# Attention values of two steps done together behind every even step, maxima dealt by pairs of steps

## The chip, the cores and the metric

The kernel runs on one core of a Trainium2 chip. The metric is the device time of the whole kernel in microseconds, the median of several runs. TensorE is called PE below (PEld its weight loads), VectorE DVE, ScalarE ACT, GpSimd POOL, SyncE SP.

## What is computed

The input x is 2 sequences of 2048 tokens with 1024 features, all in float32. One attention layer with 32 query heads and 8 key/value heads of width 32 and a block-wise feed-forward layer follow each other, each with a residual and a layer norm:

```python
qkv = x @ w_qkv.T + b_qkv
q, k, v = jnp.split(qkv, [q_dim, q_dim + kv_dim], axis=-1)
...
q = apply_rope(q, 0)
k = apply_rope(k, 0)
...
scores = jnp.einsum('bhqd,bhkd->bhqk', q, k) / math.sqrt(HEAD_DIM)
scores = jnp.where(causal[None, None, :, :], scores, jnp.float32(-1e+20))
attn = jax.nn.softmax(scores, axis=-1)
out = jnp.einsum('bhqk,bhkd->bhqd', attn, v)
...
x = _layernorm(x + _L0_attn_ref(x, L0_attn_w_qkv, L0_attn_b_qkv, L0_attn_w_o, L0_attn_b_o), axis=-1)
x = _layernorm(x + _L0_ffn_ref(x, L0_ffn_up, L0_ffn_down, L0_ffn_perm), axis=-1)
```

## The kernel before

Four stages follow each other: the projection with the rotation (to about 571 us), attention (571 to 2632 us), the output projection with the first norm, and the feed-forward layer with the second. The diff touches attention alone.

**Head groups, chunks, steps.** One key/value head of one sequence and its four query heads are a head group; there are 16, numbered p. The queries of a group are cut in four chunks c of 512, the keys in tiles kt of 128. A step is one chunk with one key tile, for all four heads; because of the causal mask, chunk c has 4(c+1) steps, so a group has 40 steps and attention 640, numbered x. Within a group, chunks begin at steps 0, 4, 12 and 24. The last four steps of a chunk are diagonal: their widths are 512, 384, 256 and 128 columns, and POOL sets the masked corner to zero. All other steps are 512 wide.

**What PE does in turn x.** It computes four scores, one per head (`scores`, tile ps_s, three banks, 98 rows by 128 columns of weights). ACT makes exponentials of them (tile probs, a ring of five steps). Between the scores PE computes maxima (`unit`, tile ps_m, four banks): products of queries and keys of later work, about 20 steps ahead, of which DVE takes the row maximum. The diagonal ones are reduced together with the mask (L737), the others by a plain reduction (L741). A chunk's maxima end with one more reduction on DVE (L748), and PE turns the result (`rows`, a transpose, L807), from where it goes as two more rows beside the queries. After the scores, PE computes the values of step x - 2 (`values`, tile ps_o: four matmuls, each with 32 columns of weights into a quarter of the partitions of one bank; the product is accumulated over a chunk). In even turns the sums of a pair follow (`pair_sums`, tile ps_m): POOL has added the exponentials of two steps (tile pairs), and PE sums them over the keys with weights of ones; DVE adds the result to l_sb. At a chunk's end ACT copies ps_o to SBUF, after the exponentials of the odd step two turns on (`copy_o`).

**The order** is written out in program order for each engine; semaphores connect them. A score n waits until exponential n - 3 is done, a maximum or a pair sum until the one four turns of ps_m before it is used, values until the exponentials of their step and, on the diagonal, POOL's mask are done, and the first values of a chunk until the copy of the last chunk's output is done.

**The deal.** How many maxima stand beside a step is set ahead: `columns_beside` gives each step a weight, the columns that PE streams in its turn apart from maxima, and `units_before` deals the loads of the maxima in proportion to the running sum of these weights, 20 steps (LEAD) ahead. For the first group, whose maxima have no work before them, a rule of its own is used.

Of the kernel before, what the change touches and what calls it, by code (L numbers as in the profile page):

```python
# [38 lines left out]
CH = 512  # L39
# [306 lines left out]
GRP = H // KV  # L346
# [3 lines left out]
TOTAL = NQ * NSTEP  # L350
# [7 lines left out]
LEAD = 20  # L358
LAG = 2
SUM_LAG = 4  # L360


MAXIMA = [(j, t, g) for c in range(CPB) for t in range(c * TPC, (c + 1) * TPC) for j in range(GRP) for g in range(c + 1)]
# [21 lines left out]
def width_of(step):  # L385
    c, kt = STEPS[step % NSTEP]
    return CH - max(kt * P - c * CH, 0)


def columns_beside(step):  # L390


    sums = 0 if step % 2 == 1 else width_of(step - SUM_LAG)
    return GRP * (width_of(step) + width_of(step - LAG) + sums)


def load_of(unit):
# [11 lines left out]
for turn in range(NSTEP):  # L409
    BESIDE.append(BESIDE[-1] + columns_beside((turn + LEAD) % NSTEP))  # L410
# [31 lines left out]
def units_at(x):  # L442

    return range(FIRST[x], FIRST[x + 1]) if x < TOTAL else range(0)


def turns():


    turn, units, pairs = 0, [], {}  # L450
    for x in range(-1, TOTAL + SUM_LAG):
        for n in range(EARLY) if x < 0 else units_at(x):
            units.append(turn)
            turn += 1
        if 0 < x - SUM_LAG + 1 < TOTAL and (x - SUM_LAG + 1) % 2 == 1:
            pairs[x - SUM_LAG + 1] = turn
            turn += 1
# [3 lines left out]
def step_of_rows(p, c):  # L461

    n = UNITS.index((p, ("rows", c)))
    return next((x for x in range(TOTAL) if FIRST[x] <= n < FIRST[x + 1]), -1)
# [5 lines left out]
def place(x):  # L470
    p, step = divmod(x, NSTEP)
    c, kt = STEPS[step]
    return p, c, kt, max(kt * P - c * CH, 0)


def ends_chunk(x):
    return 0 <= x < TOTAL and x % NSTEP + 1 in CHUNK_END
# [17 lines left out]
def attend(nc, qk_halves, v_keys, identity, w_o, perm, count, wo_hi, wo_lo, att_o, att_l, inv_parts, places):  # L495
    with ExitStack() as ctx:
        def sb(name, shape, dt):
            return ctx.enter_context(nc.sbuf_tensor(name, shape, dt))
# [18 lines left out]
        sums = sb("sums", [P, CH], F32)  # L517
# [41 lines left out]
        def diagonals_to(x):  # L559

            p, step = divmod(x, NSTEP)
            return p * NDIAG + sum(kt * P >= c * CH for c, kt in STEPS[:step + 1])

        @block.sync
        def _(sp):
# [20 lines left out]
            def store_o(x):  # L586
                p, c, _, _ = place(x)
                b, g = divmod(p, KV)
                n = p * CPB + c
                sp.wait_ge(o_copied, n + 1)  # L590
                sp.dma_start(att_o[b, g * GRP:(g + 1) * GRP, :, c * CH:(c + 1) * CH].rearrange("h d t -> (h d) t"),
                             o_sb[:, n % 2, :]).then_inc(o_stored[n % 2], DMA)

            def store_l(x):
                p, c, _, _ = place(x)
                b, g = divmod(p, KV)
                n = p * CPB + c
                sp.wait_ge(m_used, SUMS_TURN[x] + 1 + MB)
                sp.dma_start(att_l[b, g * GRP:(g + 1) * GRP, c * CH:(c + 1) * CH], l_sb[0:P:HD, n % 2, :]).then_inc(l_stored[n % 2], DMA)
# [16 lines left out]
            rows_at = {step_of_rows(q, c): (q, c) for q in range(NQ) for c in range(CPB) if step_of_rows(q, c) >= 0}  # L616
            for x in range(TOTAL + SUM_LAG + 1):
                p, step = divmod(x, NSTEP)
# [9 lines left out]
                if ends_chunk(x - LAG - 1):  # L628
                    store_o(x - LAG - 1)
                if ends_chunk(x - SUM_LAG - 1):  # L630
                    store_l(x - SUM_LAG - 1)
# [50 lines left out]
        def _(pool):  # L682
# [17 lines left out]
            def add_pair(x):  # L700

                _, c, kt, off = place(x)
                first = place(x - 1)[3]
                pool.wait_ge(exp_done, GRP * (x + 1))
                if kt * P >= c * CH:
                    pool.wait_ge(masked, diagonals_to(x))
                if x >= 5:
                    pool.wait_ge(m_ready, SUMS_TURN[x - 4] + 1)
                if first < off:
                    pool.tensor_copy(pairs[:, x // 2 % 2, :, first:off], probs[:, (x - 1) % RING, :, first:off])  # L710
                for i in range(2):
                    heads = slice(2 * i, 2 * i + 2)
                    pool.tensor_tensor(pairs[:, x // 2 % 2, heads, off:CH], probs[:, (x - 1) % RING, heads, off:CH],  # L713
                                       probs[:, x % RING, heads, off:CH], ALU.add).then_inc(added, 1)
# [82 lines left out]
        @block.tensor  # L797
        def _(pe):
            def unit(n):
                p, one = UNITS[n]  # L800
                bank = UNIT_TURN[n] % MB
                pe.wait_ge(m_used, UNIT_TURN[n] + 1)
                if one[0] == "rows":
                    if n < EARLY:
                        pe.wait_ge(ident_in, DMA)
                    pe.wait_ge(max_found, p * CPB + one[1] + 1)
                    pe.transpose(ps_m[0:GRP * TPC, bank, 0:P], neg_max[:, :, :].rearrange("p j t -> p (j t)"),  # L807
                                 ident[:, :]).then_inc(m_ready, 1)
                else:
                    j, t, g = one  # L810
                    c = t // TPC
                    if (j, t % TPC, g) == (0, 0, 0):
                        pe.wait_ge(q_loaded[c], (p + 1) * Q_LOADS * DMA)
                        if c == 0:
                            pe.wait_ge(kv_loaded[p % 2], (p // 2 + 1) * KV_LOADS * DMA)
                    w = min(CH, (t + 1) * P - g * CH)
                    pe.matmul(ps_m[:, bank, 0:w], q_st[0:ROWS, c, j, t % TPC * P:(t % TPC + 1) * P],  # L817
                              k_st[0:ROWS, p % 2, g * CH:g * CH + w], start=True, stop=True).then_inc(m_ready, 1)

            def scores(x, j):  # L820
                p, c, kt, off = place(x)
                n = x * GRP + j
                if j == 0 and kt == 0:
                    pe.wait_ge(rows_loaded, (p * CPB + c + 1) * ROW_LOADS * DMA)
                if n >= SB:
                    pe.wait_ge(exp_done, n - SB + 1)
                pe.matmul(ps_s[:, n % SB, off:CH], k_st[0:ROWS + 2, p % 2, kt * P:(kt + 1) * P],  # L827
                          q_st[0:ROWS + 2, c, j, off:CH], start=True, stop=True).then_inc(s_ready, 1)

            def values(x):  # L830
                p, c, kt, off = place(x)
                if kt == 0 and x:
                    pe.wait_ge(o_copied, p * CPB + c)
                pe.wait_ge(exp_done, GRP * (x + 1))
                if kt * P >= c * CH:
                    pe.wait_ge(masked, diagonals_to(x))
                for j in range(GRP):
                    ins = pe.matmul(ps_o[j * HD:(j + 1) * HD, off:CH], v_st[:, p % 2, kt, :], probs[:, x % RING, j, off:CH],  # L838
                                    start=(kt == 0), stop=ends_chunk(x), skip_group_check=True)
                ins.then_inc(pv_done, 1)  # L840

            def pair_sums(x):
                off, turn = place(x - 1)[3], SUMS_TURN[x]
                pe.wait_ge(m_used, turn + 1)
                pe.wait_ge(added, 2 * (x // 2 + 1))
                for j in range(GRP):
                    ins = pe.matmul(ps_m[j * HD:(j + 1) * HD, turn % MB, off:CH], ones[:, :], pairs[:, x // 2 % 2, j, off:CH],  # L847
                                    start=True, stop=True, skip_group_check=True)
                ins.then_inc(m_ready, 1)

            pe.wait_ge(ones_ready, 1)
            pe.wait_ge(causal_ready, 3)
            for n in range(EARLY):
                unit(n)
            for x in range(TOTAL + SUM_LAG):
                ns = units_at(x)
                done = 0
                for j in range(GRP if x < TOTAL else 0):
                    scores(x, j)
                    upto = -(-len(ns) * (j + 1) // GRP)  # L860
                    for n in ns[done:upto]:
                        unit(n)
                    done = upto
                if 0 <= x - LAG < TOTAL:
                    values(x - LAG)
                if x - SUM_LAG + 1 in SUMS_TURN:
                    pair_sums(x - SUM_LAG + 1)

# [698 lines left out]
```

## Time and profile before

| | us |
|---|---|
| median of 3 runs | 3363.02 |
| lowest, highest | 3359.39, 3370.1 |
| the profiled execution: its own time | 3365.32 |
| its span (first to last instruction) | 3363.6 |
| attention in it | about 571 to 2632 |

The span is what all shares and rows refer to. Weight loads and matmuls overlap, and the ends of matmuls are modelled, so the distance from one start to the next tells more than a duration.

### The profile page before, as it was taken

Reading aid. Unit: us, or ns where it says so; the run is one execution under the profiler, and the core shown is the slowest. Engines: PE = TensorE matmul, PEld = TensorE weight load, DVE = VectorE, ACT = ScalarE, POOL = GpSimd, SP = SyncE. Lnnn points to the kernel's source line nnn. Section 1 sums busy time; section 2 is a strip of 40 time slices with the busy share of each in tenths; the row PEclk is TensorE's granted clock in tenths of the full one; section 3 lists DMA queues with packets and bytes.
Section 4 is the critical chain, followed back from the end, with each engine's and each line's share of the span. In section 5 each row is a group of like instructions: output and inputs, shape, how many; then the busy total and the mean of one; then the engine's idle time right before and its main releaser. Section 6 shows DMA issues by size and latency. Waiting matters only on the chain. (4 is left out here: it accounts for less than half of the span.)

```text
span 3363.6 us, 51147 instructions
## 1 busy us (share of the span) xinstructions
PE 3231.5 (96%) x18554; PEld 1944.8 (58%) x18554; DVE 2320.0 (69%) x4766; ACT 1601.9 (48%) x3017; POOL 2085.5 (62%) x1455
## 2 busy tenths in 40 slices
PE   8999996999999999999999999999999899996996
PEld 6888885555555555555555555555553588873442
DVE  4323223888888888888888888888886466653886
ACT  3111110456666656666666656666666222114874
POOL 2444443477777777777777777777777345553776
PEclk9999997899999999999999999999999899998998
DMA  5443444010110110110110110110111434323231
GB/s 173 142 131 118 128 118 129 30 49 30 52 50 28 52 52 27 52 52 27 52 52 27 51 52 27 52 52 27 52 30 48 147 143 155 120 85 138 101 126 75
DMA packets 158587, 256.65 MB, mean 76 GB/s; under 512 B 46624, under 2 KB 55072, under 8 KB 156544
## 3 DMA queue, kind: packets, MB, share of 16 engines
q1 hardware_dynamic: 147840, 219.81, 21.4%
q0 software_dynamic: 10496, 33.57, 2.6%
q8 instruction: 149, 2.44, 0.3%
q14 instruction: 102, 0.84, 0.1%
HBM read 153.71 MB, written 98.57 MB: 75 GB/s over the span
## 5 line engine op out<-in xcount | busy, mean ns | idle before, releaser
L663 ACT ACTIVATE probs<-ps_s 128x512 f32<-128x512 f32 (+3 forms) x2560 | 1196.8, 542 | 848.1 <-PE ps_s L827 686.3
L713 POOL TENSOR_TENSOR pairs<-probs 128x1024 f32<-128x1024 f32 (+2 forms) x640 | 1231.5, 1944 | 440.1 <-ACT probs L663 392.0
L741 DVE TENSOR_REDUCE part_max<-ps_m 128x1 f32<-128x512 f32 x1536 | 1000.3, 684 | 82.0 <-PE ps_m L817 81.7
L827 PE MATMUL ps_s<-q_st,k_st 98*128 98x512 f32 (+3 forms) x2560 | 990.6, 400 | 10.5 <-ACT probs L663 6.5
L817 PE MATMUL ps_m<-k_st,q_st 96*128 96x512 f32 (+3 forms) x2560 | 908.5, 378 | 24.7 <-DMA q_st<-qk_halves 21.4
L827 PEld LDWEIGHTS ps_s<-q_st,k_st 98*128 98x128 f32 x2560 | 485.8, 190 | 561.4 <-ACT probs L663 258.1
L838 PE MATMUL ps_o<-probs,v_st 128*32 128x512 f32 (+3 forms) x5120 | 604.6, 544 | 1.9 <-POOL probs L697 1.9
L737 DVE CUSTOM_DVE_ANT_0 ps_m<-ps_m,causal 128x128 f32<-128x128 f32 (+3 forms) x1024 | 496.0, 498 | 128.8 <-PE ps_m L817 126.1
L817 PEld LDWEIGHTS ps_m<-k_st,q_st 96*128 96x128 f32 x2560 | 492.5, 194 | 112.5 <-issue 21.6
L847 PE MATMUL ps_m<-pairs,ones 128*32 128x512 f32 (+1 forms) x2560 | 307.3, 552 | 1.0 <-POOL pairs L713 1.0
L291 DVE SCALAR_TENSOR_TENSOR prod<-ps_qk,bqk,trig 128x512 f32<-128x512 f32 x160 | 109.0, 743 | 265.8 <-PE ps_qk L323 153.4
L323 PE MATMUL ps_qk<-x_hi,w_hi 128*128 128x512 f32 x640 | 251.2, 393 | 15.4 <-DVE x_lo L266 9.1
L774 DVE TENSOR_TENSOR l_sb<-ps_m,l_sb 128x512 f32<-128x512 f32 (+1 forms) x256 | 159.9, 625 | 143.7 <-PE ps_m L847 143.5
L235 ACT ACTIVATE halves<-prod 128x1024 fp32r<-128x1024 f32 x40 | 42.4, 1061 | 451.7 <-DMA qk_halves<-halves 288.2
L323 PE MATMUL ps_qk<-x_lo,w_hi 128*128 128x512 f32 x640 | 250.8, 392 | 0.0
L323 PE MATMUL ps_qk<-x_hi,w_lo 128*128 128x512 f32 x640 | 250.3, 391 | 0.0
L697 POOL TENSOR_SCALAR_AFFINE_SELECT probs<-probs 128x512 f32<-128x512 f32 x256 | 161.3, 641 | 131.5 <-ACT probs L663 131.5
L1257 PE MATMUL ps<-a_hi,wo_hi 128*128 128x512 f32 x512 | 206.4, 403 | 1.5 <-DVE a_lo L1202 1.5
L245 POOL TENSOR_TENSOR prod<-prod 128x512 f32<-128x512 f32 x40 | 76.2, 1905 | 207.7 <-DVE prod L291 207.7
L838 PEld LDWEIGHTS ps_o<-probs,v_st 128*32 128x32 f32 x5120 | 101.5, 108 | 174.2 <-ACT probs L663 129.1
L1257 PE MATMUL ps<-a_hi,wo_lo 128*128 128x512 f32 x512 | 200.9, 392 | 0.0
L1257 PE MATMUL ps<-a_lo,wo_hi 128*128 128x512 f32 x512 | 200.9, 392 | 0.0
(111 smaller groups left out, 3466.3 us busy)
## 6 DMA issues: line engine op xcount, KB each, us to landing
qk_halves<-halves SPq DMA_DIRECT2D x160, 256.0 KB
q_st<-qk_halves SPq DMA_DIRECT2D x64, 512.0 KB, 4.8
q_st<-qk_halves SPq DMA_DIRECT2D x64, 256.0 KB, 3.4
att_o<-o_sb SPq DMA_DIRECT2D x64, 256.0 KB, 2.4
z<-x_chunks SPq DMA_DIRECT2D x8, 2048.0 KB, 13.9
x_in<-x_chunks SPq DMA_DIRECT2D x7, 2048.0 KB, 12.0
first<-att_o SPq DMA_DIRECT2D x7, 2048.0 KB, 8.6
x<-x SPq DMA_DIRECT2D x24, 512.0 KB, 6.8
```

Of the source, the lines that this page charges most:

```text
L323: ins = pe.matmul(ps_qk[:, j % 2 if u == 0 else (j + QK_PAIRS) % 2, part, :], w[:, k, cols], x[:, u, k, :], start=(i == 0), stop=(i == len ...
L663: act.activation(probs[:, x % RING, j, off:CH], ps_s[:, n % SB, off:CH], ACT.Exp, scale=HD ** -0.5).then_inc(exp_done, 1)
L697: pool.affine_select(out=diagonal, in_=diagonal, compare_op=ALU.is_ge, fill=0.0, base=0, pattern=[[0, GRP], [1, P]], channel_multiplier=-1 ...
L713: pool.tensor_tensor(pairs[:, x // 2 % 2, heads, off:CH], probs[:, (x - 1) % RING, heads, off:CH], probs[:, x % RING, heads, off:CH], ALU. ...
L737: dve.tensor_tensor_reduce(ps_m[:, bank, 0:w], ps_m[:, bank, 0:w], causal[:, CH - w:CH], 1.0, LOWEST, ALU.add, ALU.max, part_max[:, j, t, ...
L741: dve.tensor_reduce(part_max[:, j, t, g:g + 1], ps_m[:, bank, 0:w], AX.X, ALU.max).then_inc(m_used, 1)
L774: dve.tensor_tensor(total, ps_m[:, turn % MB, off:CH], total, ALU.add).then_inc(m_used, 1)
L817: pe.matmul(ps_m[:, bank, 0:w], q_st[0:ROWS, c, j, t % TPC * P:(t % TPC + 1) * P], k_st[0:ROWS, p % 2, g * CH:g * CH + w], start=True, sto ...
L827: pe.matmul(ps_s[:, n % SB, off:CH], k_st[0:ROWS + 2, p % 2, kt * P:(kt + 1) * P], q_st[0:ROWS + 2, c, j, off:CH], start=True, stop=True). ...
L838: ins = pe.matmul(ps_o[j * HD:(j + 1) * HD, off:CH], v_st[:, p % 2, kt, :], probs[:, x % RING, j, off:CH], start=(kt == 0), stop=ends_chun ...
L847: ins = pe.matmul(ps_m[j * HD:(j + 1) * HD, turn % MB, off:CH], ones[:, :], pairs[:, x // 2 % 2, j, off:CH], start=True, stop=True, skip_g ...
L1257: ins = pe.matmul(ps[:, m % 4, :], w[:, k, m * P:(m + 1) * P], a[:, k, :], start=(k == 0 and i == 0), stop=(k == KT - 1 and i == 2))
```

## The change

The values of steps x - 2 and x - 1 are both computed in the even turn x, and none in odd turns. The weights of the deal are now those of a pair, the odd step and the even one after it: both get the same weight, the columns of both steps' scores, of both values and of the pair sums, and a fixed addition of 4 x 512 columns.

```diff
--- before.py
+++ after.py
@@ -358,6 +358,7 @@
 LEAD = 20
 LAG = 2
 SUM_LAG = 4
+CHANGES = 4 * CH
 
 
 MAXIMA = [(j, t, g) for c in range(CPB) for t in range(c * TPC, (c + 1) * TPC) for j in range(GRP) for g in range(c + 1)]
@@ -390,8 +391,10 @@
 def columns_beside(step):
 
 
-    sums = 0 if step % 2 == 1 else width_of(step - SUM_LAG)
-    return GRP * (width_of(step) + width_of(step - LAG) + sums)
+    even = step + step % 2
+    two = [width_of(even - 1), width_of(even)]
+    behind = [width_of(even - LAG), width_of(even - LAG + 1), width_of(even - SUM_LAG)]
+    return GRP * sum(two + behind) + CHANGES
 
 
 def load_of(unit):
@@ -861,8 +864,10 @@
                     for n in ns[done:upto]:
                         unit(n)
                     done = upto
-                if 0 <= x - LAG < TOTAL:
-                    values(x - LAG)
+                if x % 2 == 0:
+                    for y in (x - LAG, x - LAG + 1):
+                        if 0 <= y < TOTAL:
+                            values(y)
                 if x - SUM_LAG + 1 in SUMS_TURN:
                     pair_sums(x - SUM_LAG + 1)
```

Two places of PE's order show it. In the order's rows ps_s are scores, ps_m<-k_st,q_st maxima, ps_o values, ps_m<-pairs,ones pair sums and ps_m<-ident,neg_max the transpose.

The first is the end of turn 43 and turn 44, that is steps 3 and 4 of group 1, where a chunk ends. Before:

```order
L827 MATMUL ps_s<-q_st,k_st 128x128
L838 MATMUL ps_o<-probs,v_st 32x384 x4
L827 MATMUL ps_s<-q_st,k_st 128x512
L817 MATMUL ps_m<-k_st,q_st 128x512 x2
L827 MATMUL ps_s<-q_st,k_st 128x512
L817 MATMUL ps_m<-k_st,q_st 128x128
L827 MATMUL ps_s<-q_st,k_st 128x512
L817 MATMUL ps_m<-k_st,q_st 128x512
L827 MATMUL ps_s<-q_st,k_st 128x512
L807 MATMUL ps_m<-ident,neg_max 16x128
L838 MATMUL ps_o<-probs,v_st 32x256 x4
L847 MATMUL ps_m<-pairs,ones 32x512 x4
```

And of the changed kernel:

```order
L830 MATMUL ps_s<-q_st,k_st 128x128
L830 MATMUL ps_s<-q_st,k_st 128x512
L820 MATMUL ps_m<-k_st,q_st 128x512
L830 MATMUL ps_s<-q_st,k_st 128x512
L820 MATMUL ps_m<-k_st,q_st 128x512
L830 MATMUL ps_s<-q_st,k_st 128x512
L820 MATMUL ps_m<-k_st,q_st 128x512
L830 MATMUL ps_s<-q_st,k_st 128x512
L820 MATMUL ps_m<-k_st,q_st 128x128
L841 MATMUL ps_o<-probs,v_st 32x256 x4
L841 MATMUL ps_o<-probs,v_st 32x128 x4
L850 MATMUL ps_m<-pairs,ones 32x512 x4
```

The values between turns 43 and 44 (384 columns) are gone from there, turn 44 follows turn 43 without a break, and behind it stand the values of the 256-column and of the 128-column step; the transpose has moved to the next turn.

The second is turn 60, step 20 of group 1, where the next group's maxima begin. Before, from the values of turn 59 on:

```order
L838 MATMUL ps_o<-probs,v_st 32x512 x4
L827 MATMUL ps_s<-q_st,k_st 128x512
L817 MATMUL ps_m<-k_st,q_st 128x128 x3
L827 MATMUL ps_s<-q_st,k_st 128x512
L817 MATMUL ps_m<-k_st,q_st 128x128
L817 MATMUL ps_m<-k_st,q_st 128x256
L827 MATMUL ps_s<-q_st,k_st 128x512
L807 MATMUL ps_m<-ident,neg_max 16x128
L817 MATMUL ps_m<-k_st,q_st 128x256
L827 MATMUL ps_s<-q_st,k_st 128x512
L817 MATMUL ps_m<-k_st,q_st 128x256 x2
L838 MATMUL ps_o<-probs,v_st 32x512 x4
```

And of the changed kernel, from the last maximum of turn 59 on:

```order
L820 MATMUL ps_m<-k_st,q_st 128x512
L830 MATMUL ps_s<-q_st,k_st 128x512
L820 MATMUL ps_m<-k_st,q_st 128x128 x2
L830 MATMUL ps_s<-q_st,k_st 128x512
L820 MATMUL ps_m<-k_st,q_st 128x128 x2
L830 MATMUL ps_s<-q_st,k_st 128x512
L820 MATMUL ps_m<-k_st,q_st 128x256
L810 MATMUL ps_m<-ident,neg_max 16x128
L830 MATMUL ps_s<-q_st,k_st 128x512
L820 MATMUL ps_m<-k_st,q_st 128x256
L841 MATMUL ps_o<-probs,v_st 32x512 x8
L850 MATMUL ps_m<-pairs,ones 32x512 x4
```

No values stand ahead of turn 60 any more, its maxima are seven instead of nine (turn 59 has five instead of four), and two values of 512 columns with the pair sums close it.

Over one group the maxima and transposes per turn, from turn 40 on, were 4, 2, 3, 2, 5, 3, 5, 4, 5, 3, 5, 2, 4, 3, 4, 4, 5, 3, 5, 4, 9, 3, 4, 2, 6, 3, 5, 4, 5, 4, 4, 4, 7, 4, 6, 4, 5, 4, 4, 2 and are 3, 3, 3, 2, 4, 5, 4, 5, 4, 4, 4, 3, 3, 4, 4, 4, 4, 4, 4, 5, 7, 4, 4, 2, 4, 6, 5, 4, 4, 5, 4, 4, 6, 5, 5, 4, 5, 3, 4, 3.

## Rows read from the trace of the kernel before

**Rows 1.** The page: busy us of each engine over the span (share) xinstructions.

```profile
PE 3231.5 (96%) x18554; PEld 1944.8 (58%) x18554; DVE 2320.0 (69%) x4766; ACT 1601.9 (48%) x3017; POOL 2085.5 (62%) x1455
```

**Rows 2.** Stretches: length, busy PE, PEld, DVE, ACT, POOL (x), PE clock, DMA share, GB/s.

```profile
571.00:740.00 169.00, 163.86 (x862) 90.06 (x863) 145.86 (x390) 79.13 (x163) 97.46 (x70) 0.86 0.15 40
740.00:2500.00 1760.00, 1758.05 (x11252) 919.41 (x11254) 1449.02 (x3586) 1063.77 (x2296) 1273.94 (x895) 1.00 0.15 44
2500.00:2632.00 132.00, 120.61 (x756) 53.39 (x748) 81.52 (x137) 83.42 (x174) 97.85 (x69) 0.96 0.17 55
```

**Rows 3.** Groups, 740 to 2500: busy, mean ns | idle before, what ended it.

```profile
L741 DVE TENSOR_REDUCE part_max<-ps_m 128x1 f32<-128x512 f32 x1346 | 876.6, 684 | 75.7 <-PE ps_m L817 75.7
```

**Rows 4.** Timeline of PE: start, us, engine, line, op, out<-in, count [idle before].

```profile
1515.73 1.07 PE L838 MATMUL ps_o<-probs,v_st 128*32 128x512 f32 x8
1516.73 0.50 PE L827 MATMUL ps_s<-q_st,k_st 98*128 98x512 f32 x1
1517.07 0.63 PE L817 MATMUL ps_m<-k_st,q_st 96*128 96x512 f32 x2
1517.54 0.40 PE L827 MATMUL ps_s<-q_st,k_st 98*128 98x512 f32 x1
1517.77 0.28 PE L817 MATMUL ps_m<-k_st,q_st 96*128 96x256 f32 x1
1518.59 0.39 PE L817 MATMUL ps_m<-k_st,q_st 96*128 96x512 f32 x1
1518.91 1.06 PE L838 MATMUL ps_o<-probs,v_st 128*32 128x512 f32 x8
1519.79 1.04 PE L847 MATMUL ps_m<-pairs,ones 128*32 128x512 f32 x8
```

**Rows 5.** Timeline of PE's weight loads, same place.

```profile
1519.37 0.13 PEld L847 LDWEIGHTS ps_m<-pairs,ones 128*32 128x32 f32 x4 [0.30 <-DVE part_max L737]
```

**Rows 6.** Timeline of PE, DVE and ACT after a pair sum.

```profile
1507.97 0.50 PE L827 MATMUL ps_s<-q_st,k_st 98*128 98x512 f32 x1
1508.11 0.69 DVE L771 COPY l_sb<-ps_m 128x512 f32<-128x512 f32 x1 [0.28 <-PE ps_m L847]
1508.59 2.06 ACT L663 ACTIVATE probs<-ps_s 128x512 f32<-128x512 f32 x4 [1.32 <-PE ps_s L827]
```

**Rows 7.** Timeline of ACT and PE at the output's copy.

```profile
1510.52 0.63 ACT L671 ACTIVATE o_sb<-ps_o 128x512 f32<-128x512 f32 x1
1511.55 0.22 PE L817 MATMUL ps_m<-k_st,q_st 96*128 96x128 f32 x1
1511.69 0.50 PE L827 MATMUL ps_s<-q_st,k_st 98*128 98x512 f32 x1
```

**Rows 8.** Timeline of DVE and PE at turn 300 (step 20).

```profile
1552.88 1.89 DVE L741 TENSOR_REDUCE part_max<-ps_m 128x1 f32<-128x512 f32 x3
1555.17 0.50 PE L827 MATMUL ps_s<-q_st,k_st 98*128 98x512 f32 x1
1556.50 0.30 DVE L737 CUSTOM_DVE_ANT_0 ps_m<-ps_m,causal 128x128 f32<-128x128 f32 x1 [0.23 <-issue]
1558.11 1.07 PE L838 MATMUL ps_o<-probs,v_st 128*32 128x512 f32 x8
```

**Rows 9.** Timeline at the end of a chunk of one group.

```profile
1499.54 0.51 ACT L663 ACTIVATE probs<-ps_s 128x384 f32<-128x384 f32 x1
1500.12 0.64 POOL L697 TENSOR_SCALAR_AFFINE_SELECT probs<-probs 128x512 f32<-128x512 f32 x1 [2.39 <-ACT probs L663]
1501.18 1.07 PE L838 MATMUL ps_o<-probs,v_st 128*32 128x512 f32 x8
1505.01 1.23 POOL L697 TENSOR_SCALAR_AFFINE_SELECT probs<-probs 128x512 f32<-128x512 f32 x2
1506.54 0.64 PE L838 MATMUL ps_o<-probs,v_st 128*32 128x256 f32 x8
```

## The prediction

> **What bounds the kernel now.** I read the page's busy shares first: the reader sees PE busy 96% of the span and no other engine over 69% [rows 1]. Because these are averages over four stages, I then read busy time by stretch. The attention stage is everything the diff touches; its fourteen middle head groups (740 to 2500 us) hold PE busy for 1758 of 1760 us at a granted clock of 1.00 (the 2.4 GHz level), with DVE at 1449 (82%), POOL 1274 (72%) and ACT 1064 (60%) [rows 2]. So a head group takes 1760 / 14 = 125.7 us, and PE sets it. The groups of instructions say that the others wait for PE: ACT's exponentials for the scores (547.5 us), DVE's maxima for PE (75.7 us) [rows 3].
>
> "Busy" is not yet "at its peak", so I read PE's own timeline and took distances from start to start. A 512-column maximum follows a score after 0.23, and two maxima and the next score stand 0.47 / 2 = 0.235 apart; that is what an undisturbed single-pass matmul costs. Around values there are three surcharges [rows 4]: maximum to values takes 0.32 instead of 0.235 (+0.09); values to the next score takes 1.00 where values to pair sums takes 0.88 (+0.12); and the first score after values is followed after 0.34 instead of 0.23 (+0.10). One leave-and-return between 128-column matmuls and the four 32-column ones costs **0.31 us**. Rows are rounded to 0.01, so 0.28 to 0.34.
>
> How much is stall today? Widths count in proportion (a 128-column score or maximum costs 0.06). A head group has scores worth 136 full ones (4 x (28 + 4 x 1.5)) and as many maxima: 272 x 0.235 = 63.9. Values are worth 34 groups, 0.03 apiece fixed and the rest by width: 30.2. Pair sums are worth 18, 15.5. Forty trips cost 12.4. Together 122.0, so 3.7 us of the 125.7 are waits inside PE's busy time. The largest are at a step with nine maxima, where scores to values take 2.94 against 1.9 undisturbed [rows 8], and after each chunk's copy of the output on ACT, where a maximum of 128 columns is followed by its score after 0.14 instead of 0.06 [rows 7].
>
> **What the change does, part by part.**
>
> *Trips removed.* Values of the odd step leave their own turn and stand behind those of the even one, so 40 trips per head group become 20: 20 x 0.31 = **-6.2 us per head group**. The number of matmuls is unchanged. What values cost among themselves is read from their neighbour: values followed by pair sums, the same shape of matmul, take 0.88, which is four passes of 512 columns and 0.03 [rows 4]. The weights of those pair sums load at 1519.37, 0.42 before their first matmul, while the values still run [rows 5]. I therefore charge nothing for values behind values.
> The Trainium skill's page "TensorE: Matmul & The Clock Gate" (Part 3, what overlaps and what doesn't) speaks against this: a weight load runs beside matmuls in flight only when it goes to another row group. Values of both steps use all rows, so by that rule each of the 320 joints would expose loads of 0.13 and take back 42 us. The trace disagrees: the load at 1519.37 is hidden although the row group is the same.
>
> *Longer bursts.* Between two blocks of values PE now runs eight scores and about eight maxima at a stretch, where it ran four and four. Scores have three banks, maxima four, and two bounds tell whether PE waits in a burst.
> ACT: its first exponential starts 0.62 after the first score, and four take 2.06, so 0.60 for one plus 0.49 from one to the next [rows 6]. Score 8 needs exponential 5: 0.62 + 0.60 + 4 x 0.49 + 0.1 = 3.3. Undisturbed it comes at 0.10 + 14 x 0.235 = 3.4 with seven maxima ahead of it. Just free. In the pair after a chunk's end ACT also copies the output between the two steps' exponentials, 0.48 of its time (0.63 long, [rows 7]); then the bound is 3.8, and with narrow maxima PE arrives at 3.2 to 3.3. Three such pairs: about 0.45 each.
> DVE: the addition of the pair sums starts 0.14 into the burst and holds it until 0.78 [rows 6]; full maxima follow 0.60 apart (three in 1.89, one 0.68) [rows 3, 8]. Maximum k needs maximum k-4. With eight: the last needs the fourth, 0.78 + 4 x 0.60 + 0.1 = 3.3, and PE reaches it at 3.6. Free. With the mix of steps 19 and 20 (now 5 + 7 maxima and a transpose; before 4 + 9): the fifth maximum with its final reduction is done at 4.1, PE would want the ninth at 3.4, and two more such waits follow; burst 5.1 against 3.75, 1.4 of stall, where rows 8 show 1.0. The even dealing takes two maxima away there, and the missing break between the steps takes back more. The same sum gives 0.9 for steps 31 and 32, 0.6 for 25 and 26.
>
> *POOL's masks.* Values of the odd step come one step earlier, and behind a diagonal they need POOL's mask. At a chunk's end the two late masks start at 1505.01 and take 1.23, that is 6.2 after the exponentials of the 384-column step ended at 1500.05 [rows 9]. Their values begin at 1506.54 and three microseconds later: 0.9 of slack for the first. After the change the values (256 and 128 columns) stand at one place. From the same exponentials PE runs the rest of a burst (0.4 to 0.8), two values and a pair sum (2.1 in the first chunk, 2.5 elsewhere) and a burst of 2.5 to 2.7: 5.3 in the first chunk against 5.6 for the first mask, 5.8 to 6.0 in the others. So 0.1 to 0.5 per chunk, in part over waits already counted: 0.3 per head group.
>
> *Sum.* Stalls after: 1.4 + 0.9 + 0.6 + 3 x 0.45 + 0.3 + 1.1 (seven small ones of 0.1 to 0.3) = 5.7 against 3.7 today, +2.0. Net -4.2 per head group, 14 x 4.2 = 59 us. The first head group (571 to 740) has six maxima per step and DVE busy 146 of 169; the last (2500 to 2632) has no maxima in its second half [rows 2], where ACT at 0.49 per score is slower than PE: I give both together -1 (0 to -6). Total -60 from the profiled execution's 3365.3, which lies 2.3 above the median of the runs: **3304**.
>
> **Bounds.** If no stall grows: 14 x 6.2 + 5 = -92, 3273. If stalls grow by twice what I worked out: 14 x 2.2 = -31, 3334.
>
> **The rivals.**
> *Gain in full* (0.13): ACT and DVE absorb the longer bursts. For it: 18% and 40% idle time. Against: three and four banks, filled within a burst. 3273.
> *The joint costs a weight load* (0.05): four loads of 0.13 exposed at each of 320 joints [rows 5] take back 42 us: 3346. By the row, where such loads are hidden, it is unlikely.
> It is what the rule of the Trainium skill's page "TensorE: Matmul & The Clock Gate", cited above, would do in this kernel.
> *Slower: bursts starve* (0.08). Place: the second half of each burst. The four banks give DVE 2.4 us of work while two values and a pair sum keep PE 2.7, so DVE idles in each pair; if handing a bank over costs more than my 0.1, each pair loses. The point: 0.31 per pair, plus today's share. At 0.38 of extra stall in each of the 280 pairs the middle stretch loses 0.07 x 280 = 20 us: 3385. For it: three of twenty pairs already pass the point by my sums. Against: full pairs have 0.1 to 0.3 of room.
> *No change* (0.04): stalls grow by just 6 us per head group, or the surcharges only move to another place. 3360.
> The Trainium skill's page "Perfetto Trace Analysis", Optimization Strategy, says that a repeating gap on the engine to be saturated can mean too few buffers. The waits of rows 7 and 8 agree in kind, and this is where the rival that starves would show.
>
> **How the numbers follow.** My forecast 0.70; it spans 3285 to 3335. The range that holds 8 in 10 takes in the full gain and the weight-load rival's near side: 3268 to 3342. About 0.3% (10 us) is what a measurement of this kernel tells from none. Faster: 0.70 + 0.13 + 0.05 = 0.88; same 0.04; slower 0.08.
>
> **What the profile after would show.** PE's timeline: values x16 (or two x8, 0.88 apart) only at even steps, and 320 fewer surcharges; a head group of 121.5 us. Values to values at 0.88 proves the joint free; 1.0 would prove the rival. PE's waits at steps 19 and 20 over 1 us; PE's score after the ACT copy late by half a microsecond. DVE's share in the middle stretch up from 82% to 85%. Stages before 571 us and after attention unchanged to 2 us. Wrong would make me: many pairs with a wait of 0.3 in the second half of the burst, values that wait for POOL at every chunk's end by over 1 us, or a granted clock under 1.00 in the middle stretch.

## The result and the profile after

The changed kernel takes 3357.26 us (median of 10 runs, 3349.06 to 3358.73) against 3364.79 us of the kernel before beside it (10 runs, 3358.68 to 3370.71). The ratio is 0.9975, with a 95% interval of 0.9964 to 0.9985: faster, but by a quarter of a per cent, where 1.8% was forecast. 3304 was predicted and 3357 lies outside 3268 to 3342.

The page of the changed kernel, its busy shares and the granted clock:

```profile
PE 3206.7 (96%) x18554; PEld 1968.4 (59%) x18554; DVE 2284.8 (68%) x4766; ACT 1585.6 (47%) x3017; POOL 2080.4 (62%) x1455
PEclk9999998899999999999999999999999899998998
```

The busy shares look as before [rows 1]. Then the stretches, as in [rows 2] (length, then busy time of PE, PEld, DVE, ACT and POOL, PE's clock, DMA share, GB/s), first with attention's head, middle and tail and what follows it, then the fourteen middle head groups exactly:

```profile
571.00:740.00 169.00, 162.83 (x865) 87.60 (x864) 144.56 (x390) 80.76 (x166) 97.97 (x71) 0.89 0.14 40
740.00:2488.00 1748.00, 1729.61 (x11261) 942.61 (x11264) 1420.29 (x3586) 1048.57 (x2298) 1271.54 (x896) 0.99 0.15 44
2488.00:2620.00 132.00, 122.32 (x742) 54.47 (x734) 76.91 (x136) 80.73 (x171) 94.56 (x67) 0.94 0.17 56
2620.00:3348.00 728.00, 656.04 (x3002) 426.04 (x3002) 464.79 (x439) 290.91 (x321) 393.18 (x296) 0.95 0.34 123
```

```profile
738.00:2486.00 1748.00, 1729.61 (x11258) 942.18 (x11256) 1420.29 (x3586) 1048.28 (x2296) 1271.40 (x895) 0.99 0.15 44
```

Fourteen head groups take 1748 us where they took 1760: 124.9 each and not 125.7, and not the 121.5 of the forecast. Two things in the row are new: PE is busy 1730 of 1748 us, so there are now visible gaps, and its clock is 0.99 instead of 1.00. The other stretches differ by 3 us together. (The profiled execution of the changed kernel took 3349.94 us, one of the two fastest of the ten; its rows so show 15.4 us of gain, twice the 7.5 of the medians.) So nearly all of the missing gain is in the middle stretch.

The trips (each leave-and-return between the 128-column matmuls and the 32-column ones) are saved, and that step can be read directly. PE's timeline at a pair of full steps, turns 298 and 299 (columns as in [rows 4]):

```profile
1540.40 0.39 PE L830 MATMUL ps_s<-q_st,k_st 98*128 98x512 f32 x1
1540.63 0.39 PE L820 MATMUL ps_m<-k_st,q_st 96*128 96x512 f32 x1
1540.95 1.93 PE L841 MATMUL ps_o<-probs,v_st 128*32 128x512 f32 x16
1542.69 1.04 PE L850 MATMUL ps_m<-pairs,ones 128*32 128x512 f32 x8
1543.66 0.50 PE L830 MATMUL ps_s<-q_st,k_st 98*128 98x512 f32 x1
1544.00 0.63 PE L820 MATMUL ps_m<-k_st,q_st 96*128 96x512 f32 x2
```

Two blocks of values take 1542.69 - 1540.95 = 1.74 us, 0.87 each: values behind values cost what values ahead of pair sums cost (0.88 in [rows 4]), and the joint is free. The surcharges stand once per pair where they stood twice: 0.32 before the values, 0.97 for the pair sums, 0.34 after the first score. With 20 trips less, a head group without any wait would take 122.0 - 6.2 = 115.8 us. It takes 124.9. So **9.1 us of a head group are waits or slow matmuls, against 3.7 before**: that is where the gain went.

Over the fourteen groups I summed, turn by turn, how much the distances on PE's timeline exceed the undisturbed ones. The largest entries, as means per head group (before, after): turns of step 20, 0.8 and 1.8; step 32, 0.6 and 1.2; steps 2, 6 and 14 together, 0.5 and 1.6; steps 25 and 26, 0.3 and 0.7; steps 10 and 11, 0.3 and 0.6; steps 3 and 23, 0.3 and 0.6. Here is step 20 in one head group, turn 300, the place of [rows 8]:

```profile
1545.88 0.39 PE L830 MATMUL ps_s<-q_st,k_st 98*128 98x512 f32 x1
1546.11 0.22 PE L820 MATMUL ps_m<-k_st,q_st 96*128 96x128 f32 x1
1546.54 0.33 PE L820 MATMUL ps_m<-k_st,q_st 96*128 96x128 f32 x1 [0.21 <-DVE part_max L744]
1546.71 0.45 PE L830 MATMUL ps_s<-q_st,k_st 98*128 98x512 f32 x1
1547.14 0.33 PE L820 MATMUL ps_m<-k_st,q_st 96*128 96x128 f32 x1
1547.80 0.33 PE L820 MATMUL ps_m<-k_st,q_st 96*128 96x128 f32 x1 [0.34 <-DVE part_max L740]
1547.97 0.45 PE L830 MATMUL ps_s<-q_st,k_st 98*128 98x512 f32 x1
1548.36 0.38 PE L820 MATMUL ps_m<-k_st,q_st 96*128 96x256 f32 x1
1548.94 0.28 PE L810 MATMUL ps_m<-ident,neg_max 128*16 128x128 f32 x1 [0.20 <-DVE part_max L740]
1548.97 0.48 PE L830 MATMUL ps_s<-q_st,k_st 98*128 98x512 f32 x1
1549.29 0.28 PE L820 MATMUL ps_m<-k_st,q_st 96*128 96x256 f32 x1
1549.51 3.56 PE L841 MATMUL ps_o<-probs,v_st 128*32 128x512 f32 x16
```

The narrow maxima, undisturbed 0.06 apart, come after 0.43 (1546.11 to 1546.54) and 0.66 (1547.14 to 1547.80), because DVE has not released a bank. From the first score to the values it takes 3.63, where [rows 8] show 2.94 with two maxima more. This head group was the slowest here before and is among the slowest now: in most of the fourteen the same stretch took 2.60 and takes 3.29. The gaps of 0.21 and 0.34 are the same in all fourteen. And the values then take 1552.82 - 1549.51 = 3.31 for the two blocks, almost twice 1.74. The stretches say why:

```profile
1545.90:1549.40 3.50, 2.75 (x12) 1.54 (x10) 3.24 (x14) 2.28 (x5) 2.85 (x2) 1.00 0.01 2
1549.50:1552.80 3.30, 3.30 (x17) 0.81 (x20) 1.07 (x6) 0.59 (x1) 2.34 (x2) 0.52 0.02 5
```

And the first of them in the kernel before, where its step 20 stands at 1555.20:

```profile
1555.20:1558.10 2.90, 2.87 (x17) 1.80 (x13) 2.37 (x15) 1.96 (x4) 2.90 (x2) 1.00 0.01 3
```

In the wait PE is busy 2.75 of 3.5 us and DVE 3.24; in the 3.3 us after it the granted clock is 0.52, which is the lower of its two levels, 1.2 GHz, for almost all of the stretch. Before, the stretch of the same step kept 1.00, and PE had hardly a gap (2.87 of 2.90 busy). The fall happens in 8 of the 14 head groups of the profiled run, always here, and costs about 1.6 us each, 0.9 per head group on average. In the next head group, for comparison, the same values run at the upper level (1.74 apart):

```profile
1675.08 1.92 PE L841 MATMUL ps_o<-probs,v_st 128*32 128x512 f32 x16
1676.82 1.04 PE L850 MATMUL ps_m<-pairs,ones 128*32 128x512 f32 x8
```

The Trainium skill describes this kind of loss in "TensorE: Matmul & The Clock Gate", A second HAM failure mode: short idle times between groups of matmuls while PSUM banks are cycled, and a clock that goes down and up. This trace agrees in kind: the gaps are of 0.20 to 0.34 us, in the cycling of ps_m's four banks, and the lower level follows them in 8 of 14 cases.

The third new wait is at a chunk's first pair. ACT and PE in turn 294 (step 14), the place that answers to [rows 7]:

```profile
1526.25 0.63 ACT L674 ACTIVATE o_sb<-ps_o 128x512 f32<-128x512 f32 x1
1526.73 2.12 ACT L666 ACTIVATE probs<-ps_s 128x512 f32<-128x512 f32 x4
1526.79 0.39 PE L820 MATMUL ps_m<-k_st,q_st 96*128 96x512 f32 x1
1527.43 0.50 PE L830 MATMUL ps_s<-q_st,k_st 98*128 98x512 f32 x1 [0.25 <-ACT probs L666]
1527.77 0.40 PE L820 MATMUL ps_m<-k_st,q_st 96*128 96x512 f32 x1
1528.10 1.92 PE L841 MATMUL ps_o<-probs,v_st 128*32 128x512 f32 x16
```

ACT copies the output at 1526.25 between the exponentials of the two steps; the next four start at 1526.73. PE's maximum at 1526.79 is followed by its score only at 1527.43, 0.64 later instead of 0.24.

Two groups of DVE's lines in the middle stretch; the first is to be compared with [rows 3], the second is the addition of the pair sums:

```profile
L744 DVE TENSOR_REDUCE part_max<-ps_m 128x1 f32<-128x512 f32 x1345 | 869.2, 682 | 7.1 <-PE ps_m L820 5.9
L777 DVE TENSOR_TENSOR l_sb<-ps_m,l_sb 128x512 f32<-128x512 f32 x224 | 139.9, 625 | 243.2 <-PE ps_m L850 243.2
```

DVE's maxima hardly wait for PE any more (5.9 us in this stretch where it was 75.7): its queue is kept full within a burst. It idles until the pair sums are there instead: 243.2 us ahead of their additions, where it was 97.5.

### The profile page after: what moved, and what is told of

Same layout as the page of the kernel before. It is cut to its first block and busy times, and to the rows that moved or that the text cites. A ratio compares the mean times of both kernels' runs of the same rounds, so it can differ in the third digit from the quotient of the medians.

```text
span 3348.2 us, 51147 instructions
## 1 busy us (share of the span) xinstructions
PE 3206.7 (96%) x18554; PEld 1968.4 (59%) x18554; DVE 2284.8 (68%) x4766; ACT 1585.6 (47%) x3017; POOL 2080.4 (62%) x1455
## 5 line engine op out<-in xcount | busy, mean ns | idle before, releaser
L666 ACT ACTIVATE probs<-ps_s 128x512 f32<-128x512 f32 (+3 forms) x2560 | 1179.4, 548 | 852.7 <-PE ps_s L830 803.8
L830 PE MATMUL ps_s<-q_st,k_st 98*128 98x512 f32 (+3 forms) x2560 | 973.4, 393 | 13.6 <-ACT probs L666 8.0
L820 PE MATMUL ps_m<-k_st,q_st 96*128 96x512 f32 (+3 forms) x2560 | 943.2, 384 | 34.5 <-DMA q_st<-qk_halves 19.6
L841 PE MATMUL ps_o<-probs,v_st 128*32 128x512 f32 (+3 forms) x5120 | 551.6, 549 | 1.1 <-POOL probs L700 1.1
L841 PEld LDWEIGHTS ps_o<-probs,v_st 128*32 128x32 f32 x5120 | 135.5, 110 | 253.6 <-issue 120.9
```

The source lines that it names most:

```text
L666: act.activation(probs[:, x % RING, j, off:CH], ps_s[:, n % SB, off:CH], ACT.Exp, scale=HD ** -0.5).then_inc(exp_done, 1)
```

## The experiments

**Theory A.** The trips are saved as forecast. The longer bursts take most of it back: in them PE waits for ACT (the copy in their middle, three score banks) and for DVE (four banks, most at steps 20 and 32), and behind the longest wait PE's clock drops. A burst is a stretch of 128-column matmuls between two trips. **Rival B.** The deal of maxima is what loses, and the order of values would pay in full. Further rivals belong to single runs. For all kernels the tables and rows speak of the middle fourteen head groups; "rest" is a group's time less the undisturbed sum (122.0 with 40 trips, 115.8 with 20, 116.4 with 22).

| kernel | median us | ratio to before, 95% | head group | rest |
|---|---|---|---|---|
| kernel before | 3364.8 | 1 | 125.7 | 3.7 |
| changed kernel | 3357.3 | 0.9975 (0.9964 to 0.9985) | 124.9 | 9.1 |
| values_only | 3378.6 | 1.0040 (1.0025 to 1.0055) | 126.3 | 10.5 |
| deal_only | 3349.3 | 0.9957 (0.9943 to 0.9972) | 124.6 | 2.6 |
| copy_early | 3326.7 | 0.9889 (0.9870 to 0.9908) | 122.9 | 7.1 |
| dve_loads | 3334.6 | 0.9909 (0.9892 to 0.9926) | 123.6 | 7.8 |
| copy_loads | 3326.5 | 0.9892 (0.9875 to 0.9908) | 122.8 | 7.0 |
| sums_odd | 3355.2 | 0.9973 (0.9964 to 0.9983) | 125.4 | 3.4 |
| banks43 | 3477.5 | 1.0336 (1.0319 to 1.0353) | 132.6 | 16.8 |
| deal_loads_single | 3358.6 | 0.9986 (0.9976 to 0.9996) | 125.3 | 3.3 |
| break_only | 3324.1 | 0.9880 (0.9863 to 0.9897) | 122.6 | 6.2 |
| copy_break | 3306.9 | 0.9827 (0.9811 to 0.9843) | 121.5 | 5.1 |

### The two parts of the change, alone

values_only has the values of two steps together and the old deal:

```diff
-    even = step + step % 2
-    two = [width_of(even - 1), width_of(even)]
-    behind = [width_of(even - LAG), width_of(even - LAG + 1), width_of(even - SUM_LAG)]
-    return GRP * sum(two + behind) + CHANGES
+    sums = 0 if step % 2 == 1 else width_of(step - SUM_LAG)
+    return GRP * (width_of(step) + width_of(step - LAG) + sums)
```

> Edit: the values of two steps together as in the changed kernel, but the maxima dealt as before (each step by its own columns, nine beside step 20). Theory A (the trips away from 128-column matmuls are saved, 6.2 us per head group, and longer bursts take it back as waits for ACT and DVE and, at step 20, as a lower granted clock): step 20 waits longer than in the changed kernel, its clock drops at least as often, 3355 to 3375 us. Rival B (the move pays in full and the new deal loses it): 3300 to 3335 us.

It took 3378.6 us, a little above theory A's range. Its middle stretch (columns as before):

```profile
738.00:2507.00 1769.00, 1747.47 (x11260) 943.25 (x11259) 1434.06 (x3588) 1047.89 (x2298) 1272.17 (x896) 1.00 0.15 43
```

1769 / 14 = 126.3 us per head group, slower than before although 20 trips are saved. The wait at step 20 is 1.7 us and not longer than in the changed kernel, so that part of the expectation missed. The clock dropped once and not eight times, so that part missed too, although the wait ahead of it is as long. All other waits grew by about 2.3 us per head group, 1.5 of them at steps 24, 26, 32 and 34, which had 6, 5, 7 and 6 maxima. Rival B is out: the order of values alone does not pay at all.

deal_only has the new deal, and values in each turn:

```diff
-                if x % 2 == 0:
-                    for y in (x - LAG, x - LAG + 1):
-                        if 0 <= y < TOTAL:
-                            values(y)
+                if 0 <= x - LAG < TOTAL:
+                    values(x - LAG)
```

> Edit: the new deal of maxima by pairs, but values in every turn as before. Theory A: waits of about 3.0 to 3.5 us per head group as before, clock 1.00 in the middle stretch, 3355 to 3366 us. Rival B (the new deal is what loses): 3375 us or more.

It took 3349.3 us, below the range: faster than the changed kernel.

```profile
733.00:2478.00 1745.00, 1744.79 (x11258) 914.66 (x11257) 1447.06 (x3585) 1063.85 (x2296) 1274.32 (x896) 1.00 0.16 44
```

The waits fell from 3.7 to 2.6 us per head group (step 20 from 0.8 to 0.6, step 32 from 0.6 to 0.4) and PE is busy 1744.8 of 1745. So the gain of the change is that of its deal; the values' part, on top of the deal, costs 6 us by the ratios and 8 by the medians (the two intervals overlap a little).

### Where the waits come from

sums_odd keeps the two values together and puts the pair sums into the odd turn:

```diff
-SUM_LAG = 4
+SUM_LAG = 5
...
-    behind = [width_of(even - LAG), width_of(even - LAG + 1), width_of(even - SUM_LAG)]
+    behind = [width_of(even - LAG), width_of(even - LAG + 1), width_of(even - 4)]
```

> Edit to the changed kernel: the sums of a pair are computed in the odd turn (one turn later), so the two values still stand together but each pair of turns again leaves the 128-column matmuls twice and no burst is longer than one turn. Theory A: the waits of long bursts go (to 3.5 us per head group or less) and 20 trips of 0.31 come back (+6.2), together 124.5 to 126.5 us per head group and 3350 to 3372 us. Rival (the waits come from where the values stand, the ring and the masks, not from the bursts' length): waits stay near 8 and the kernel is at 3420 us or more.

It took 3355.2 us:

```profile
735.00:2490.00 1755.00, 1746.47 (x11257) 916.38 (x11255) 1423.80 (x3585) 1070.18 (x2296) 1274.88 (x896) 1.00 0.15 44
```

125.4 us per head group, with 40 trips again and only 3.4 of waits: theory A's numbers. With each burst one turn long, the values standing together as in the changed kernel, 5.7 of the 9.1 us are gone and the trips are back. So the burst's length makes most of it, not the place of the values. At step 20 the wait fell only from 1.8 to 1.2, where deal_only, with the same maxima, has 0.6; there this edit puts DVE's addition of the pair sums right ahead of the narrow maxima, and PE waits for it:

```profile
1547.99 0.33 PE L820 MATMUL ps_m<-k_st,q_st 96*128 96x128 f32 x1
1548.84 0.33 PE L820 MATMUL ps_m<-k_st,q_st 96*128 96x128 f32 x1 [0.52 <-DVE l_sb L777]
```

PE stood still for 0.5 us there in all fourteen groups, and the clock did not drop once.

banks43 gives a bank of the maxima to the scores:

```diff
-SB, MB = 3, 4
+SB, MB = 4, 3
```

> Edit to the changed kernel: scores have four banks of PSUM and maxima three, instead of three and four. Theory A (bursts wait for banks): the waits behind ACT's copy in turns 2, 6 and 14 fall below 0.3 each, and those for DVE at steps 20, 25 and 32 grow by more than 1 us each, full pairs too get waits; in sum slower than the changed kernel, 3370 to 3440 us. Rival (DVE's banks are no limit, only its speed is): 3340 to 3357 us.

It took 3477.5 us, more than theory A expected:

```profile
751.00:2607.00 1856.00, 1833.84 (x11256) 917.37 (x11256) 1422.77 (x3584) 1082.91 (x2295) 1272.45 (x896) 0.99 0.14 41
```

The rest grows to 16.8 us per head group, and the clock dropped 12 times. Three maxima in flight are too few: waits grew by 0.2 to 0.7 us in most pairs, full ones too, although DVE is busy only 1423 of 1856 us. So in those pairs the banks and not DVE's speed are the limit. Two parts missed. The waits at steps 20, 25 and 32 grew by about 0.4 us each and not by more than 1. And the waits behind ACT's copy became 0.45, 0.44 and 0.41 us and not less than 0.3; perhaps DVE's waits in the same turns hide what the fourth score bank gave. At step 20 itself the first score stands 3.3 us ahead of the values in eight of fourteen groups, as with four banks, and in that stretch DVE has hardly a pause:

```profile
1211.40:1214.70 3.30, 2.75 (x14) 1.57 (x12) 2.97 (x14) 2.25 (x5) 2.77 (x2) 1.00 0.00 0
```

DVE is busy 2.97 of 3.30 us. There its own work is the limit, and the number of banks is not. "Perfetto Trace Analysis" of the Trainium skill (Optimization Strategy) says that a gap which repeats can mean too few buffers; this run agrees, except at step 20.

### The copy of the output

copy_early moves the copy ahead by one turn:

```diff
-                if ends_chunk(x - LAG):
-                    copy_o(x - LAG)
+                if ends_chunk(x - 1):
+                    copy_o(x - 1)
```

> Edit to the changed kernel: ACT copies a chunk's output one turn earlier, right after the exponentials of the even turn in which its last values are computed, when PE is busy with values and pair sums and ACT has nothing to do. Theory A: the waits in turns 2, 6 and 14 (0.56, 0.50 and 0.55 us in the changed kernel) fall below 0.2 each, 1.1 to 1.3 us per head group, 3338 to 3345 us. Rival (three score banks alone make these waits, the copy only stands beside them): no change, 3353 to 3360 us.

It took 3326.7 us, 31 below the changed kernel, more than expected. ACT and PE at the same chunk's end as above:

```profile
1509.49 1.04 PE L850 MATMUL ps_m<-pairs,ones 128*32 128x512 f32 x8
1509.74 0.60 ACT L674 ACTIVATE o_sb<-ps_o 128x512 f32<-128x512 f32 x1
1511.08 4.03 ACT L666 ACTIVATE probs<-ps_s 128x512 f32<-128x512 f32 x8 [0.75 <-PE ps_s L830]
1513.77 0.42 PE L830 MATMUL ps_s<-q_st,k_st 98*128 98x512 f32 x1
1514.03 0.40 PE L820 MATMUL ps_m<-k_st,q_st 96*128 96x512 f32 x1
1514.36 1.92 PE L841 MATMUL ps_o<-probs,v_st 128*32 128x512 f32 x16
```

The copy (1509.74) lies beside the pair sums, where ACT had nothing to do; eight exponentials then follow without a break (4.03), and the maximum after the last score comes 0.26 behind it, the values 0.33 behind that: no wait. The waits at steps 2, 6 and 14 fell from 0.56, 0.50 and 0.55 to 0.15, 0.22 and 0.06: 1.2 us per head group, 17 us in all, as expected but for the 0.22, which was to be under 0.2. Another 11 come from the clock: it dropped once in the middle stretch and not eight times. (The two profiled executions differ by 25 us and their middle stretches by 27, the medians by 31.) The wait at step 20 had not changed (1.8 us), and in one head group its stretches read:

```profile
1532.10:1535.70 3.60, 2.85 (x12) 1.54 (x10) 3.34 (x15) 2.33 (x5) 2.89 (x2) 1.00 0.01 2
1535.70:1538.40 2.70, 2.70 (x26) 0.68 (x24) 1.13 (x6) 0.60 (x1) 2.40 (x2) 1.00 0.02 4
```

PE is busy 2.85 of 3.6 us, as in the changed kernel, and the clock stays at 1.00. So the wait stood ahead of every one of the eight drops, but alone it does not decide one: in the changed kernel the other six groups have the same gaps, and so have thirteen groups here that kept the clock. What else decides, these runs do not tell, and so they do not show either that the earlier copy is what keeps the clock up.

### DVE's work and the deal

dve_loads deals maxima by what DVE takes for them:

```diff
-    diagonal = g == t * P // CH
-    return min(CH, (t + 1) * P - g * CH) + (224 if diagonal else 144)
+    last = (j, t % TPC, g) == (GRP - 1, TPC - 1, t // TPC)
+    return min(CH, (t + 1) * P - g * CH) + 70 + (790 if last else 0)
```

> Edit to the changed kernel: the deal counts a maximum as what DVE took for it in the trace (its width and 70 columns, and 790 more for a chunk's last one, for the final reduction and the transposed rows). The pair of steps 19 and 20 then has 4.8 us of DVE work and not 5.4. Theory A: the wait at step 20 (1.84 us and 0.88 in its values) falls below 1.3 in sum, the granted clock stays 1.00 there, 3335 to 3348 us. Rival (the waits only move to other pairs, the number of maxima counts, of which step 20 now has nine): 3352 to 3362 us.

It took 3334.6 us, just below the range. Step 20 waits 1.3 us and not 1.8, the clock never dropped. But steps 2, 24 and 36 wait more (0.8, 0.75, 0.3), so without the clock's 0.9 the gain is 0.3 us per head group: the waits did move, as the rival said. That the clock held is as theory A expected, but it held in copy_early too, with the wait unchanged, so the shorter wait is not shown to be the reason.

copy_loads has both edits.

> Edit to the changed kernel: both edits of copy_early (the output copied one turn earlier) and dve_loads (maxima dealt by what DVE takes). Theory A (two separate waits of long bursts): the gains add, head groups of 122.3 us against 122.9 and 123.6, 3312 to 3320 us. Rival (both gains are the same thing, the lower clock at step 20, which one of them is enough to lift): no better than copy_early, 3324 to 3330 us.

It took 3326.5 us, the same as copy_early. The rival is right here: what dve_loads had won was nearly all clock, and copy_early had that already.

deal_loads_single puts this deal on values in every turn, so it differs from deal_only by `load_of` alone.

> Edit to the kernel before: values in every turn as there, and the maxima dealt by pairs and by what DVE takes (the deal of dve_loads). Theory A (the deal helps short bursts too, but the 40 trips stay at 12.4 us per head group): waits of 1.5 to 2.5 us, head groups of 123.7 to 124.6 us, 3333 to 3350 us, so slower than copy_loads. Rival (with a good deal the order of values is worth nothing): equal to copy_loads within 0.2%.

It took 3358.6 us, 9 more than deal_only and above the range; this deal is worse than the change's for short bursts (nine maxima at step 20 instead of seven; steps 2, 5, 20 and 32 wait about 0.2 us more each). That it is slower than copy_loads by 32 us, with 3.3 us of rest and 40 trips, is as expected.

### Trips where they help

In the pairs of turns with the longest waits, the wait costs more than a trip. break_only and copy_break let values stand apart in two of twenty pairs (19 and 20, 31 and 32), on the changed kernel and on copy_early; in these two pairs each turn computes the values of the step just before it:

```diff
-                if x % 2 == 0:
-                    for y in (x - LAG, x - LAG + 1):
-                        if 0 <= y < TOTAL:
-                            values(y)
+                apart = (x + x % 2) % NSTEP in (20, 32)
+                for y in (x - 1,) if apart else (x - LAG, x - LAG + 1) if x % 2 == 0 else ():
+                    if 0 <= y < TOTAL:
+                        values(y)
```

> Edit to the changed kernel: in two of the twenty pairs of turns of a head group, those with the most work for DVE (19 and 20, 31 and 32), the two values stand apart again, one behind each turn. Theory A: two trips come back (+0.6 us per head group), the wait at step 20 falls from 2.7 us (with its slow values) to under 1, that at step 32 from 1.15 to under 0.6, and the granted clock stays 1.00 in the whole middle stretch: 123.2 us per head group, 3332 to 3340 us. Rival (the wait at step 20 is the final reduction and the transposed rows, which a break can't help): 3355 to 3366 us.

It took 3324.1 us, 33 below the changed kernel and below the range. PE at turn 300 again, from the first score to the values and the pair sums:

```profile
1531.02 0.50 PE L830 MATMUL ps_s<-q_st,k_st 98*128 98x512 f32 x1
1533.56 1.06 PE L841 MATMUL ps_o<-probs,v_st 128*32 128x512 f32 x8
1534.44 1.04 PE L850 MATMUL ps_m<-pairs,ones 128*32 128x512 f32 x8
```

2.54 us for the turn up to the values, where it was 3.63 in the same head group; the values take 0.88, at the upper clock. Its stretch:

```profile
735.00:2451.00 1716.00, 1709.67 (x11257) 935.23 (x11256) 1422.32 (x3586) 1047.41 (x2296) 1271.79 (x895) 1.00 0.16 45
```

The waits fell by 1.25 (step 20) and 0.8 (step 32), the clock gave back 0.9, two trips cost 0.6: 2.3 us per head group, as the table shows.

> Edit to copy_early (output copied one turn earlier): the values of turns 19 and 20, 31 and 32 stand apart again. Theory A: the waits at steps 20 and 32 fall from 1.82 and 1.15 us to 0.7 and 0.5 and cost two trips of 0.31, so 121.5 to 121.9 us per head group, 3302 to 3312 us. Rival (waits only move behind the break): 3324 to 3330 us as copy_early.

```profile
740.00:2441.00 1701.00, 1700.22 (x11258) 933.93 (x11257) 1422.40 (x3586) 1057.56 (x2296) 1273.40 (x895) 1.00 0.16 45
```

1701 / 14 = 121.5 us per head group, 3306.9 us: in the range of theory A, and faster than both kernels. PE's visible gaps are gone (1700.2 of 1701). The two edits' gains of 33 and 31 us add to 50 and not 64; the difference is about the clock's share, which came back with either of them.

## Why the prediction was wrong

- **PE bounds the stage, and a trip costs 0.31.** Right. The surcharges stand in the trace after as often as they should. sums_odd and the changed kernel differ by 20 trips: (125.4 - 3.3) - (124.9 - 8.5 - 0.9) = 6.6, 0.33 each, when the waits summed turn by turn (3.3 and 8.5, which with the slow values is 0.3 above the table's rest) and the slow values (0.9) are taken off.
- **The joint is free.** Right: 1.74 for two blocks. The rule of "TensorE: Matmul & The Clock Gate" in the Trainium skill (Part 3), by which each joint would expose a weight load, disagrees with this trace too.
- **Longer bursts.** This is the step that failed. The term "stalls after 5.7 against 3.7, +2.0" was mis-sized: the rest is 9.1 against 3.7, **+5.4 us per head group**, 3.4 more than forecast. That is 48 us over fourteen groups, and as much as the profiled execution misses (3349.9 against 3304, 46 us); the medians miss 53, and where the other 7 us lie no profile shows. Its mechanism held in the main: the large waits are at the places named, for DVE and ACT as named; that at step 20 is DVE's own work and not the number of its banks (banks43). Three pieces were short. (1) Step 20 took 1.8 us and not 1.4. (2) Behind it the clock fell, which the sum did not have at all: 0.9. I had named a granted clock under 1.00 as a way to be wrong, and gave it no price and no chance. (3) The rest was larger everywhere: steps 32, 25 and 26 and the copies came 0.3, 0.1 and 0.25 above their terms, and all small waits together, with the masks, were put at 1.4 and are 2.9: at chunk ends (steps 3, 10 and 11, 23) 1.2, the others in pieces of 0.05 to 0.2. The bounds took one engine at a time, with 0.1 us to hand a bank over, and looked at one matmul of a burst. That waits add where both engines are near their bound may be why; no run isolates it. Only the pairs of full steps with eight or nine maxima and no copy behaved as worked out (at most about 0.2 each).
- **The copy.** 0.45 each was forecast, 0.50 to 0.56 measured; copy_early shows the copy as the cause.
- **POOL's masks.** No run isolates them. In the turns where the late values stand (steps 0, 4, 12 and 24) all waits together are 0.07 to 0.14 us each, so the masks cost at most 0.4 per head group; 0.3 was forecast.
- **The deal.** I weighed it as one clause of a pair. deal_only shows that it is worth 1.1 us per head group by itself, more than the whole change, and values_only that without it the change would have been slower.
- **Readings.** The 2.94 us of [rows 8] are of the slowest head group; most took 2.60, so the wait there was 0.7 to 0.8 and not 1.0. DVE's share was to rise to 85% and came to 81% (1420 of 1748 us). The total of -60 gives 3305 from 3365.3 and 3303 from the median; the 3304 stands between.
- **The rivals.** "No change" had 0.04 and came nearest (3360); its mechanism, that stalls grow by about the 6 us that trips give, is close to what happened (5.4). "Bursts starve" (0.08) had the waits in the second half of a burst right, but not that every pair loses: a pair lost 0.27 us on average, most of it in a few pairs.

## What to carry to other kernels

A switch between matmul shapes has a price that can be read from start-to-start distances, but the breaks that such switches make are also when the consumers catch up. Before work is gathered into longer bursts, count banks against the burst for every consumer together, and move whatever stands in the middle of a consumer's burst (here a copy of 0.6 us) to the break. Then gather selectively: here two of twenty pairs are better left apart.

## What the runs showed of the hardware

PE's clock can fall to its lower level after a turn in which PE was busy 2.75 of 3.5 us, with gaps of 0.20 to 0.34 us; it added about 1.6 us to two blocks of values each time. The same gaps were followed by the drop in 8 of 14 groups in one kernel and in 1 of 14 in another (copy_early), and the gap of 0.5 us in sums_odd by none. What decides a drop stays open. So does whether the number of drops varies between executions of one kernel: the ten of the changed kernel span 3349 to 3359 us with mean granted clocks of 0.972 to 0.974, and one of them was profiled.
